# Attention and expert layer on one core: scores ahead of the beside step, the maxima's transfers ahead of k's, and both gated halves summed by TensorE

### What does this kernel compute?

```python
# attention: 16 heads of 8, blocks of 64 tokens; block 0 sees all keys, block i sees blocks i-1, i, i+1
q, k, v = xn @ Wq + bq, xn @ Wk + bk, xn @ Wv + bv
p = softmax(q @ k.T / sqrt(8)) ; attn = (p @ v) @ Wo + bo
# experts: 8 heads of 16; 16 experts per head with 64 hidden values, the two best are kept
t = (xn @ Wm + bm) per head ; w = softmax(t @ expert_emb) ; topw, topi = top_k(w, 2)
eo = gelu(t @ W1[e] + b1[e]) @ W2[e] + b2[e]          # for all 16 experts
comb = sum over the kept e of topw * eo ; ffn = comb @ Wo + bo
out = x + attn + ffn
```

### Which lines change?

Three things are changed. In each pair of the GELU stage TensorE makes the two score chunks ahead of the beside step, and VectorE takes their maxima ahead of what it does for that step. In SyncE's order the k transfers and the load of y go from the end of the GELU stage to the softmax stage, behind the transfers of its maxima. GpSimd no longer adds the halves: `combine` sums both with twice as many matmuls into the same bank, and GpSimd's three splits follow one another.

```diff
     for i in range(PAIRS):
+        order += [("ch", 2 * i), ("ch", 2 * i + 1)]
         if i in beside:
             order.append(beside[i])
-        order += [("ch", 2 * i), ("ch", 2 * i + 1)]
...
-            def softmax_phase(p, more):
+            def softmax_phase(b, p, more):
                 uses.phase(uses_of_softmax(more))
                 place_max(1, p)
+                if more:
+                    restack_k(1 - p)
+                load_y(b)
                 if more:
                     spread_gates()
...
                 if early:
                     restack_q(1 - p)
-                    restack_k(1 - p)
-                load_y(b)
...
             def softmax_phase(more):
                 uses.phase(uses_of_softmax(more))
-                add_halves(FH - 2)
-                add_halves(FH - 1)
                 pool.wait_ge(xr_in, xr_s.up(16))
...
                 if early:
                     power()
-                for j in range(FH - 2):
-                    add_halves(j)
-                    if early and j == 2:
-                        split_t()
-                    if early and j == 3:
-                        split_q()
-                    if early and j == 4:
-                        split_k()
+                    split_t()
+                    split_q()
+                    split_k()
...
                 for i in range(PAIRS):
+                    take_max(2 * i)
+                    take_max(2 * i + 1)
                     if with_out and i == TURN_O0:
                         normalise_o(0)
...
-                    take_max(2 * i)
-                    take_max(2 * i + 1)
...
                 claim("comb")
+                pe.wait_ge(g_free, uses.full(("sec", PAIRS - 1)))
                 for group in range(2):
-                    pe.wait_ge(halves_added, added_s.up(FH // 2))
-                    for q in range(4):
-                        ins = mm(c_bank[32 * q:32 * (q + 1), :], head_sum[:, group, :], gated[:, 8 * group + 2 * q, :],
-                                 start=(group == 0), stop=(group == 1), skip_group_check=True)
+                    for u in range(2):
+                        for q in range(4):
+                            ins = mm(c_bank[32 * q:32 * (q + 1), :], head_sum[:, group, :],
+                                     gated[:, 8 * group + 2 * q + u, :], start=(group + u == 0),
+                                     stop=(group + u == 2), skip_group_check=True)
...
                     hidden(2 * i, p)
-                    beside(i, with_out, early)
...
                     score_chunks(i, p)
+                    beside(i, with_out, early)
```

More of the change, by code:

```diff
@@ L276, in program @@
         hid_ready, prob_ready = sem("hid_ready"), sem("prob_ready")
-        halves_added = sem("halves_added")
         residual_ready, y_out = sem("residual_ready"), sem("y_out")
@@ L396, in body @@
             def body(b, p, more, more2, more3):
-                softmax_phase(p, more)
+                softmax_phase(b, p, more)
                 if more:
@@ L824, in _ @@
             mm = nc.tensor.matmul
-            xn_s, gate_s, hid_s, prob_s, added_s, t_in_s, q_in_s, k_in_s, m_in_s = (Count() for _ in range(9))
+            xn_s, gate_s, hid_s, prob_s, t_in_s, q_in_s, k_in_s, m_in_s = (Count() for _ in range(8))
             uses = Uses()
```

### What did one profiled run look like?

How to read it: one execution, slowest core, us unless ns; L and a number is a source line. 1 busy time by engine, 2 the same in 40 slices (tenths; PEclk the granted TensorE clock), 3 DMA queues, 4 the chain that set the end, 5 groups by cost and what they waited for, 6 DMA issues and landing times.

```text
span 1274.0 us, 41173 instructions
## 1 busy us (share of the span) xinstructions
PE 1039.8 (82%) x17952; PEld 501.6 (39%) x17952; DVE 906.8 (71%) x1760; ACT 798.8 (63%) x882; POOL 450.1 (35%) x411
## 2 busy tenths in 40 slices
PE   2588878888887888878888788888878888788896
PEld 1234334343443434335343353434434343343434
DVE  8767686776777667686666867767777686867772
ACT  1358566674756657566575666757576585666764
POOL 4353251514415143250532506234162433515121
PEclk9699999999999999989989999998999899999999
DMA  1853647345274452645426464462745435373440
GB/s 53 163 105 70 125 83 149 72 96 100 61 151 87 95 94 63 139 87 108 96 56 131 87 120 85 86 121 67 150 87 106 94 73 126 79 139 68 92 86 11
DMA packets 114172, 122.96 MB, mean 97 GB/s; under 512 B 19053, under 2 KB 80877, under 8 KB 113886
## 3 DMA queue, kind: packets, MB, share of 16 engines
q1 hardware_dynamic: 113994, 120.33, 46.9%
HBM read 10.24 MB, written 4.19 MB: 11 GB/s over the span
## 4 chain that ended last, share of the span: by engine, by line
DVE 41%; PE 32%; SPq 10%; POOL 6%; issue 5%; ACT 4%; DMA 2%; DVEq 0%; ACTq 0%; POOLq 0%
DVE mx L681 17%; DVE gated L704 8%; SPq L315 5%; ACT arena L534 4%; SPq L323 3%; PE c_bank L927 3%; PE u_bank L956 3%; PE u_bank L844 3%; PE ring L940 3%; PE s_bank L883 3%; PE ring L905 3%; PE u_bank L850 2%; DVE v_dg L671 2%; DMA q_st<-m_parts 2%; DVE xn L606 2%
## 5 line engine op out<-in xcount | busy, mean ns | idle before, releaser
L549 ACT ACTIVATE arena<-ring 128x1024 f32<-128x1024 f32 x512 | 498.1, 1021 | 368.1 <-PE ring L905 368.0
L455 POOL TENSOR_TENSOR gated<-gated 128x512 f32<-128x512 f32 x128 | 174.2, 1361 | 592.5 <-DVE gated L704 591.3
L905 PE MATMUL ring<-t_st,w_st 99*32 99x512 bf16 x4096 | 279.4, 388 | 0.0
L534 ACT ACTIVATE arena<-ring 128x1024 f32<-128x1024 f32 (+1 forms) x256 | 218.0, 927 | 59.8 <-PE ring L940 59.6
L681 DVE TENSOR_REDUCE mx<-s_bank 128x1 f32<-128x512 f32 (+1 forms) x256 | 159.1, 622 | 100.3 <-PE s_bank L883 97.0
L905 PEld LDWEIGHTS ring<-t_st,w_st 99*32 99x32 bf16 x4096 | 113.2, 98 | 197.7 <-issue 117.4
L681 DVE TENSOR_REDUCE mx<-c_bank 128x2 f32<-128x384 f32 (+1 forms) x384 | 165.6, 459 | 0.0
L940 PE MATMUL ring<-q_st,k_st 64*64 64x64 bf16 (+2 forms) x4096 | 98.3, 218 | 68.5 <-DMA q_st<-m_parts 35.4
L917 PE MATMUL g_bank<-arena,weights 128*32 128x512 f32 x1024 | 144.3, 637 | 0.0
L917 PE MATMUL u_bank<-arena,weights 128*32 128x512 f32 x1024 | 138.1, 612 | 0.0
L940 PEld LDWEIGHTS ring<-q_st,k_st 64*64 64x64 bf16 x4096 | 68.0, 108 | 138.7 <-ACT arena L534 80.3
(11 more groups left out here) (115 smaller groups left out, 1336.8 us busy)
## 6 DMA issues: line engine op xcount, KB each, us to landing
gated<-gates SPq DMA_DIRECT2D x256, 256.0 KB, 5.4
t_st<-t_parts SPq DMA_DIRECT2D x96, 128.0 KB, 4.7
q_st<-q_parts SPq DMA_DIRECT2D x96, 128.0 KB
k_st<-k_parts SPq DMA_DIRECT2D x96, 128.0 KB, 2.5
xt<-in_x SPq DMA_DIRECT2D x16, 256.0 KB, 4.8
y<-in_x SPq DMA_DIRECT2D x16, 256.0 KB, 3.0
out<-y SPq DMA_DIRECT2D x16, 256.0 KB, 5.6
q_st<-m_parts SPq DMA_DIRECT2D x192, 4.0 KB, 2.3
```

The lines of the kernel that those rows point to most:

```text
L455: nc.gpsimd.tensor_tensor(gated[:, 2 * j, :], gated[:, 2 * j, :], gated[:, 2 * j + 1, :], ALU.add).then_inc(halves_added, 1)
L534: nc.scalar.activation(prob_half[g // 4][:, g % 4, at:at + UNIT_WIDTH[n]], src, ACT.Exp).then_inc(prob_ready, 1)
L549: nc.scalar.activation(hid[:, gi % G_RING, :, :], ring[:, gi % 2, :, :], ACT.Gelu).then_inc(hid_ready, 1)
L905: ins = mm(ring[32 * q:32 * (q + 1), gi % 2, a, :], w1_st[:, t * P + 32 * q:t * P + 32 * (q + 1)], t_st[p][:, h, :], start=True, stop=True)
```

### How long did it take before?

| | before |
|---|---|
| median of three runs | 1273.54 us |
| profiled execution | 1276.1 us, span 1274.0 us |
| mean granted TensorE clock | 0.952 |
| TensorE busy | 1039.8 us (82%) |
| VectorE busy | 906.8 us (71%) |
| ScalarE busy | 798.8 us (63%) |
| GpSimd busy | 450.1 us (35%), 174.2 us of it in 128 additions of halves (L455) |

### What did the forecast say?

The prediction took TensorE to pace the kernel, though idle behind VectorE's gating and the maxima's transfers where the change acts. 1273.5 - 30 (softmax stage) - 43 (GELU stage) = 1200 us; likeliest 1205 as loops give back part, range 1172 to 1242.

### Did it help?

Change in run time: -7.9%.

| | before | after |
|---|---|---|
| median | 1275.0 us (4 runs, 1269.55 to 1277.25) | 1174.2 us (4 runs, 1173.6 to 1174.25) |
| span of the profiled execution | 1274.0 us | 1172.1 us |
| mean granted TensorE clock | 0.952 | 0.979 |

The ratio is 0.9214, 95% interval 0.9183 to 0.9245: 100.8 us less. The forecast was 1205 us, with a range of 1172 to 1242.

A forecast was written before the change was run, and what follows sets the result against it.

The forecast's parts named there:

- The forecast of the direction and the total: Whole kernel: faster by over 0.5% at chance 0.91, within 0.5% 0.04, slower 0.05; likeliest 1205 us, range 1172 to 1242.
- Step 1: Softmax stage: moved transfers start combine earlier, less its doubling; net about 2.1 us in 15 batches, less some 2: 30 us.
- The earlier start of combine: Softmax stage: without the wait for the maxima's transfers, the fifth group's scores are done 2.8 us earlier.
- The doubling of combine: Softmax stage: combine goes from 16 passes at 3.64 us to 32 at about 4.3 us, 0.7 us more.
- The move of the transfers itself: Softmax stage: the maxima's transfers, issued from about 641 us, land by about 647, and the 3.82 us wait goes.
- Step 2: GELU stage: scores ahead of the beside step let TensorE fill its waits; 2.9 us in 15 batches, 43 us.
- The logits' wait: GELU stage: TensorE's wait on gating before the logits was to lose 1.5 us a batch.
- the wait of the transposition back: GELU stage: TensorE's wait on gating before the transposition back was to lose 0.7 us a batch.
- the others together 0.7 us: GELU stage: the waits of all other beside steps on gating were together to lose 0.7 us a batch.
- the loop of gating, beside step, second matmuls and gating stays: GELU stage: this loop was to remain after the reordering, as was TensorE's own work; no separate size given.
- Step 3: Softmax stage: GpSimd's additions lie off combine's path, since combine then waits only for the last gating; no size given.
- The strongest way to the other side: Combine slow for all 32 passes (7.3 us), reordering only trades waits: about 1290 us; slower by over 0.5% had chance 0.05.

### Why the kernel became faster, and why the prediction was right and wrong

**The main cause.** TensorE and VectorE each run their work in a fixed order and hand four PSUM banks to each other. Each pair of the GELU stage holds at most one beside step (a transposition, a projection, the logits and the like), the scores, and the second matmuls that VectorE gates. Before, both engines put the beside step ahead of the scores: TensorE idled until VectorE's gating freed a bank, then VectorE idled until the beside step was made, worked on it, and only then read the scores. With the scores first on both, each engine has work for the other's time. TensorE's waits on the gating fell from 106.5 to 31.8 us, and the GELU stage from 57.2 to 50.1 us on average. With the moved transfers and TensorE's sums but neither new order, the kernel took 1287.7 us; with TensorE's order in addition 1266.2, with VectorE's instead 1291.7, with both 1174.2. So 92 us or more of the 113.5 need both orders. The new order put alone into the kernel before gave 1195.0 us, 80 us less. The granted clock had a smaller part: from its means over the two spans (0.952 of 1274.0 us, 0.979 of 1172.1 us) an estimate gives it 37 us at most (61 us of full-speed time lost before, 25 after), and with the new order alone it was 0.945, no higher than before. The Trainium skill (PSUM — Partial Sum Buffer, "Engine vs sequencer instructions") says that VectorE's queue is strict first in, first out. The trace agrees: in one pair of the kernel before, scores made from 622.81 us were read at 625.96, behind four operations of the beside step.

**The forecast of the direction and the total** held: faster, 1205 us with 1172 to 1242, measured 1174.2, at the edge of the range. That was in part luck: the softmax stage was to give 30 us and cost 7, the GELU stage was to give 43 us and gave over 100, and the two errors cancelled in part.

**Step 1, that the softmax stage gives 2.1 us a batch, 30 us in all, failed.** The softmax stage holds the second half of the scores with their exponentials, and combine, the matmuls that sum the gated values over experts. It went from 19.5 to 20.0 us. Two terms were mis-sized. The earlier start of combine was put at about 2.8 us, from the batch with the longest wait (3.82 us). Over 15 batches that wait is 35.4 us, 2.4 a batch, and part of the time was not lost because the exponentials were the next limit: combine starts 9.2 us after the table load instead of 10.1, 0.9 us gained. The doubling of combine was put at 0.7 us, by comparing 3.64 us for 16 passes in that same batch with 4.3 for 32. The 4.3 was near the measured mean of 4.4; what was wrong was the 3.64 taken for 16, whose mean is 2.8. The granted clock from 650.80 to 655.45 us there was 0.50. At full clock 16 passes take 1.95 us and 32 take 3.64 us, and where the clock is down they take up to 5.34. Combine grew from 2.8 to 4.4 us, 1.6 us. The first two of these stretches have combines of 16 passes, one in the kernel before and one in the full change with GpSimd's additions kept; the other two are combines of 32 in the kernel after (the granted clock is the third number from the end):

```profile
650.80:655.45 4.65, 4.63 (x55) 1.82 (x58) 3.45 (x5) 1.73 (x2) 1.62 (x3) 0.50 0.00 0
```

```profile
665.85:667.80 1.95, 1.95 (x26) 0.62 (x28) 1.88 (x3) 1.21 (x2) 0.80 (x1) 1.00 0.56 148
```

```profile
593.18:596.82 3.64, 3.64 (x42) 1.25 (x44) 3.47 (x6) 1.23 (x2) 0.07 (x1) 1.00 0.50 138
```

```profile
662.39:667.73 5.34, 5.34 (x42) 1.60 (x44) 4.88 (x7) 1.24 (x2) 2.17 (x2) 0.68 0.29 76
```

The move of the transfers itself was judged rightly. With it undone the kernel took 1200.5 us, 26 us more. It removes a queue of SyncE's issues: k's six and y's took 5.1 us ahead of the maxima's, which had been ready 3.0 us when their turn came.

**Step 2, that the GELU stage gives 2.9 us a batch, had the mechanism half right and the size wrong.** It gave 7.1. The logits' wait was to lose 1.5 us and lost 1.25 (40.3 to 21.5 us in 15 batches), the wait of the transposition back 0.7 and lost 1.3. The term that failed is "the others together 0.7 us": the waits on the gating of all other beside steps lost 2.4 us a batch (40.9 to 4.5 us in all). The interval with the turned maxima alone fell from 5.83 to 3.78 us, and those of all other beside steps became shorter as well. The waits on the gating were put at "about 110 us", and the trace has 106.5, of which the two lines cited for it hold 65.6. They lost 5.0 us a batch, so the other 2.1 us were no wait on the gating. The prediction did not count VectorE's idling for beside results (30.8 us before the logits' maximum, now 1.8) nor finished scores that lie unread, nor the higher clock at the logits. It also held that the loop of gating, beside step, second matmuls and gating stays. With TensorE's order alone, which fills TensorE's waits on the gating, only 21.5 us came; then TensorE waited 22.7 us on the gating, and 87.5 us on the unread score banks.

**Step 3, that GpSimd's additions lie off the path, was only half right.** The additions are GpSimd's sums of the two gated halves, which the change gives to combine. In the softmax stage combine starts as early with them, 9.1 to 9.2 us after the table load. In the GELU stage they were not free. With them kept the kernel took 1171.3 us, 2.9 us less than without, though its combine lasts 1.7 us less. The 1.3 us that the GELU stage is longer takes up most of that: 0.3 us in the interval of the turned maxima (4.13 for 3.78) and 1.6 us at the logits in 10 batches of 15, where the granted clock fell (in one of them to 0.53 over 3 us). So dropping the additions in exchange for 16 more passes gave next to nothing either way. TensorE idles 1.77 us there for 1.42, and the clock never fell after the shorter idle time. But it stayed at 1.00 after the longer one in 5 batches of 15, and no run changed that idle time alone, so why it falls stays open.

**The strongest way to the other side** was combine at the slow pace and waits only exchanged, at about 1290 us. Both parts exist. The first happened in part, in 7 of 15 batches, at 5.0 to 5.3 us where 7.3 was feared. The second is what either order alone does: 1266.2 and 1291.7 us.

### What carries over to other kernels?

Where two engines hand banks to each other, an order is a property of both queues: moved on one side only it trades one wait for another, so ask for each queue what finished work lies behind it unread. Read a wait's size over all its occurrences, not from the timeline of one batch, and read the granted clock beside a duration before using it as the price of an operation. A queue of transfer issues on one engine has a length of its own, and a late small transfer can be waiting for it alone.

### What did the runs show of the hardware?

- The same combine of 32 passes took 3.64 us in eight batches and 5.04 to 5.34 us in seven, often in turn, with the same work ahead of it: over the 10 us before it TensorE was busy 7.0 us in each of the fifteen. What decides between them is not settled. The Trainium skill (TensorE: Matmul & The Clock Gate, "The HAM clock gate") describes the throttled clock, 1.2 GHz, as the default that activity releases to 2.4 GHz. The two levels agree with the 0.50 and 1.00 seen here.
- A running GpSimd instruction holds up some of VectorE's operations until it ends. In the kernel before, the second cast of the maxima (32x128, float32 to bf16, from SBUF) took 0.21 us in the 7 cases with no GpSimd instruction running. In the 25 others it ended 0.08 us after the GpSimd instruction that had started before it, after 0.33 to 1.08 us. The subtraction behind it, with both inputs in SBUF, took 0.28 us alone and ended 0.14 us after GpSimd's, after up to 1.27 us. So the cast's mean depends on when GpSimd runs: 729 ns before, 432 ns in the full change with the additions kept and 280 ns in the full change. The comparison behind the logits (128x512, float32) takes 923 ns on average with the additions kept and 699 ns without. The Trainium skill (SBUF — State Buffer, "SBUF: two separate sides") tells of one pair of ports that VectorE, with two inputs in SBUF or in a two-port mode, and GpSimd lock against each other for a whole instruction. The trace agrees for the subtraction and the comparison. Whether the cast ran in a two-port mode no run shows.
